# Attention and routed experts on one core: ScalarE's order of work at step 0 of a turn

## The chip, the core and the metric

The kernel runs on one core of one Trainium2 chip. The metric is the device time of that core in microseconds. A core has five engines that run their own instruction streams and meet only at semaphores: TensorE (PE; its weight loads are shown apart as PEld), VectorE (DVE), ScalarE (ACT), GpSimd (POOL) and SyncE (SP), which issues most DMAs.

## What is computed

The reference, cut to what matters here (b = 8 batches, n = 1024 tokens, dim = 128, 8 heads of 64, one shared k and v):

```python
h = _layernorm(x) * (1 + ca) + sa
xn = layer_norm(h, norm_g)
q = xn @ Wq; k, v = split(xn @ Wkv)
q = l2norm(q * 16) * 4; k = l2norm(k) * 4
attn = softmax(einsum('bhid,bjd->bhij', q, k))
out = einsum('bhij,bjd->bhid', attn, v) ... @ Wout
x = x + ga * layer_norm(out, out_norm_g)
h = _layernorm(x) * (1 + cb) + sb
x = x + gb * moe(h)      # 8 experts, one chosen per token, relu squared
```

## The kernel before, in words

The 8192 tokens are 64 tiles of 128. The work has three stages: a start-up that loads and folds weights and prepares the first 8 tiles (to about 75 us), the attention (to about 1240 us), and the experts' blocks (from about 1290 us).

The attention runs in **turns**. Turn M = 8b + m belongs to batch b (b = 0 to 7) and has 8 **steps** s = 0 to 7. A step handles one piece of scores: 256 keys by 512 query columns, as a 128 x 1024 tile. Every engine walks the same turns and steps in an order that is written out by hand, in a function `macro(b, par, m)` of its own. In step s, with X = 8M + s:

- PE computes the scores of X + 2 (L1042, four matmuls) and then the product of the probabilities of X - 1 with v (L1157 and L1160, 16 matmuls in turn, called PV below). v is held as a high and a low half, and so are the probabilities: `probs` read as bf16, and `rest`.
- ACT takes the exponential of the scores of X + 2 from PSUM (L610).
- DVE computes `rest` of X, what bf16 leaves of `probs` (L842). PV of the next step waits for it.

Around this pipeline, each turn prepares the tile t = M + 8 for the next batch and finishes an earlier tile. The parts near the change:

- PE, step 0: the projection of tile t. q goes to the PSUM bank `ps_m0` (L1052) and k and v to `ps_m1` (L1054), each as a product that the profile counts as two matmuls. Then scores and PV as in each step.
- ACT, step 0: the exponential (L610), then `copy_qkv`: q from `ps_m0` to SBUF (L581), k and v from `ps_m1` (L583), and the squares of q and k (L587).
- PE, step 1: the output projection (L1086) writes `ps_m0` again and the transposition of `h2` (L1095) writes `ps_m1`. So L1086 waits for the copy of q and L1095 for that of k and v. Then scores and PV.
- ACT, step 1: the copy of a finished attention output, `o_raw`, out of `ps_o` (L636), then a copy of `h2T` (L641) and the step's exponential.
- DVE, step 1: `rest` (L842), then the reciprocal of the row sums (L850), which needs `o_raw`, then the sums of the squares (L743, L745), which need ACT's squares.
- POOL, step 1: `o_sum` from `o_raw` (L479), then the rsqrt of the norms (L474), for which ACT (v, L595) and DVE (q and k, L752) wait in step 3.

The projections run in turns 0 to 55 only (t < 64); the output projection L1086 runs from turn 5 on. Every four turns the tokens of four tiles are routed to experts: DVE does that in step 7 of the turns with m mod 4 = 1 and in step 4 of those with m mod 4 = 2, and PE adds five small matmuls in step 3 of the latter. Turns 8 to 55 are the body of a loop that holds two batches, run three times.

The waits that matter, of PE at step 1 and of PE's PV:

```python
wait(pe, s_qcp, upto(t + 1, NT))      # before L1086
wait(pe, s_kvcp, upto(t + 1, NT))     # before L1095
wait(pe, s_ocp, 2 * M + s1 // 4)      # before the PV that starts a new ps_o
wait(pe, s_rest, X)                   # before every PV
```

Of the kernel before, what the change touches and what calls it, by code (L numbers as in the profile page):

```python
# [24 lines left out]
def build(nc, x, norm_g, wq, wkv, wout, out_g, router, fc, proj, c, wmod, out):  # L25
    NB, N, D = x.shape
    H = 8
    INNER = wq.shape[1]
    DH = INNER // H
    E, _, HID = fc.shape  # L30
    TB = N // P
    NT = NB * TB
# [22 lines left out]
    with ExitStack() as ctx:  # L55
# [220 lines left out]
        def wait(eng, s, v):  # L276

            if not isinstance(v, int) or v > 0:
                eng.wait_ge(s, v)

        def known(v, lo, hi):

            return not isinstance(v, int) or lo <= v < hi
# [10 lines left out]
        def sweep(eng, macro):  # L294

            for m in range(TB):
                macro(0, 0, m)
            with eng.Fori(0, NB // 2 - 1) as i:
                for par in (1, 0):
                    for m in range(TB):  # L300
                        macro(eng.snap(2 * i + (2 - par)), par, m)
            for m in range(TB):
                macro(NB - 1, 1, m)
            for m in range(HT + 3):
                macro(NB, 0, m)
# [5 lines left out]
        def group_of(b, m):  # L311

            return 2 * b - 2 if m < 5 else 2 * b - 1
# [244 lines left out]
        @block.scalar  # L558
        def _(act):
            a = nc.scalar  # L560
            act.wait_ge(s_c, 16)
            a.activation(silu_T[:], c_T[:], ACT.Exp, scale=-1.0).then_inc(s_silu, 1)
            act.wait_ge(s_modmm, 1)
            a.copy(modc[:].rearrange("b (a n) -> b a n", a=2), ps_s[0:NB, 0, :, 0:3 * D]).then_inc(s_modcp, 1)
            act.wait_ge(s_cw, 1)
            a.copy(wq_sb[:], ps_s[:, 1, 0, :])
            a.copy(wkv_sb[:], ps_s[:, 1, 1, 0:2 * DH]).then_inc(s_wf, 1)
            act.wait_ge(s_rT, 1)
            a.copy(routerT[:], ps_m1[:, 0:E]).then_inc(s_rcp, 1)

            def copy_hTa(t):
                wait(act, s_ja, t + 1)
                wait(act, s_jkv, t)
                a.copy(hT_a[:], ps_m0[:, 0:P]).then_inc(s_hT, 1)

            def copy_qkv(t, k):

                wait(act, s_jq, t + 1)
                wait(act, s_qn, t - 1)
                wait(act, s_vst, t - 1)  # L580
                a.copy(qkv[:, k, 0:INNER], ps_m0[:, 0:INNER]).then_inc(s_qcp, 1)  # L581
                wait(act, s_jkv, t + 1)
                a.copy(qkv[:, k, INNER:INNER + 2 * DH], ps_m1[:, 0:2 * DH]).then_inc(s_kvcp, 1)  # L583
                wait(act, s_kvcp, t + 1)
                wait(act, s_qcp, t + 1)
                wait(act, s_ss, t)
                a.activation(sq[:], qkv[:, k, 0:NQK * DH], ACT.Square, scale=0.25).then_inc(s_sq, 1)  # L587

            def high_v(t, k, par, m, v_free):

                wait(act, s_rq, t + 1)
                wait(act, s_kvcp, t + 1)
                wait(act, s_pv, v_free)
                wait(act, s_ones, 1)
                a.activation(v_hl[:, par, m, 0:DH], qkv[:, k, NQK * DH:(NQK + 1) * DH], ACT.Copy,  # L595
                             scale=rq[:, NQK:NQK + 1]).then_inc(s_vhi, 1)

            def high_parts(t):

                wait(act, s_qn, t + 1)  # L600
                wait(act, s_qkT, 32 * t)
                qn3 = qn[:].rearrange("p (h d) -> p h d", d=DH)
                a.copy(qs[:, 0:NQK, 0:DH], qn3)
                a.copy(qs[:, H, DH:2 * DH], qn3[:, H, :]).then_inc(s_hi, 1)

            def exp_scores(X, k):

                wait(act, s_scores, X + LOOK + 1)
                wait(act, s_pv, X + LOOK - RING + 1)
                a.activation(probs[:, k % RING, :], ps_s[:, k % 2, :, :].rearrange("p k n -> p (k n)"),  # L610
                             ACT.Exp).then_inc(s_exp, 1)

            for t in range(TB + 1):
                copy_hTa(t)
                if t >= 1:
                    high_v(t - 1, (t - 1) % 2, 0, t - 1, 0)
                if t < TB:
                    copy_qkv(t, t % 2)
                if t >= 1:
                    high_parts(t - 1)  # L620
            for k in range(LOOK):
                exp_scores(k - LOOK, k)

            def macro(b, par, m):
                M = b * TB + m
                ta, t, r, r1, r2 = M + 9, M + 8, M - 4, M - 5, M - 6
                for s in range(NS):
                    X = M * NS + s

                    if s in (1, 5):  # L630
                        U = 2 * M - 1 if s == 1 else 2 * M
                        if known(M - (s == 1), 0, NT):
                            wait(act, s_pv, 4 * (U + 1))
                            wait(act, s_onorm, U - 1)
                            um = 1 if s == 1 else 0
                            a.copy(o_raw[:, um, :, :].rearrange("p (k t) d -> p k (t d)", k=2),  # L636
                                   ps_o[:, :, 0:2 * VC]).then_inc(s_ocp, 1)
                    if s == 1 and known(r2, 0, NT):
                        wait(act, s_jh, r2 + 1)
                        wait(act, s_jl, r2)  # L640
                        a.copy(h2T[:], ps_m1[:, 0:P]).then_inc(s_h2T, 1)  # L641
                    if s == 2 and known(r1, 0, NT):
                        wait(act, s_jy, r1 + 1)
                        wait(act, s_yn, r1)
                        a.copy(y_o[:], ps_m0[:, 0:D]).then_inc(s_y, 1)
                    if s == 3 and known(t, 0, NT):
                        high_v(t, m % 2, 1 - par, m, NS * TB * b)
                    if s == 4 and known(r2, 0, NT):
                        k = (m - 6) % GT
                        wait(act, s_jl, r2 + 1)  # L650
                        if k == 0:
                            wait(act, s_ch, group_of(b, m) + 1)
                        a.copy(lg[:, k, :], ps_m1[:, 0:E]).then_inc(s_lg, 1)
                    if s == 4 and isinstance(b, int) and b == 0:
                        wait(act, s_pj, m + 1)
                        a.copy(pj_hl[:, m, :, 0, :], ps_m0[:].rearrange("p (j d) -> p j d", j=HC)).then_inc(s_pjc, 1)
                    if s == 4 and known(t, 0, NT):
                        high_parts(t)
                    if s == 6 and known(r, 0, NT):
                        wait(act, s_jo, r + 1)  # L660
                        wait(act, s_jy, r)
                        a.copy(oT[:], ps_m1[:].rearrange("p (j n) -> p j n", n=P)).then_inc(s_oT, 1)
                    if known(X + LOOK, 0, NT * NS):
                        exp_scores(X, (s + LOOK) % NS)
                    if s == 6 and known(ta, 0, NT):
                        copy_hTa(ta)
                    if s == 0 and known(t, 0, NT):
                        copy_qkv(t, m % 2)

            sweep(act, macro)  # L670

            def copy_hT(j, k):
                wait(act, f_T, j + 1)
                wait(act, f_F, j - 1)
                wait(act, f_hL, j - 1)
                a.copy(hT[:, k % 2, :], ps_o[:, k % 2, 0:P]).then_inc(f_hT, 1)

            def do_relu(j, k):
                wait(act, f_F, j + 1)
                wait(act, f_sq, j - 1)  # L680
                a.activation(relu[:, k % 2, :], ps_s[:, 0, k % 2, :], ACT.Relu).then_inc(f_rl, 1)

            def square(j, k):
                wait(act, f_rl, j + 1)
                wait(act, f_D, j - 1)
                wait(act, f_gL, j - 1)
                a.activation(act2[:, k % 2, :], relu[:, k % 2, :], ACT.Square).then_inc(f_sq, 1)

            run_blocks(act, (copy_hT, 3), (do_relu, UP_AHEAD), (square, UP_AHEAD))
# [559 lines left out]
```

## Time and profile before

| | |
|---|---|
| median of 3 runs | 1487.92 us (1487.08 to 1490.17) |
| the profiled execution: its time | 1490.59 us |
| its span, first to last instruction | 1488.5 us |
| PE busy | 1320.8 us (89%) |
| DVE busy | 1252.6 us (84%) |
| ACT busy | 917.2 us (62%) |
| POOL busy | 798.9 us (54%) |
| mean granted TensorE clock | 0.951 |

The profile page describes one execution. Busy time is the union of an engine's instructions; a PE that is busy is not PE at its peak, since matmuls overlap. In the timeline, a row gives the start, the duration, the engine, the line and the operation, and, in brackets, how long the engine had been idle before it and which instruction ended that.

### The profile page before, as it was taken

Reading aid. Unit: us, or ns where it says so; the run is one execution under the profiler, and the core shown is the slowest. Engines: PE = TensorE matmul, PEld = TensorE weight load, DVE = VectorE, ACT = ScalarE, POOL = GpSimd, SP = SyncE. Lnnn points to the kernel's source line nnn. Section 1 sums busy time; section 2 is a strip of 40 time slices with the busy share of each in tenths; the row PEclk is TensorE's granted clock in tenths of the full one; section 3 lists DMA queues with packets and bytes.
Section 4 is the critical chain, followed back from the end, with each engine's and each line's share of the span. In section 5 each row is a group of like instructions: output and inputs, shape, how many; then the busy total and the mean of one; then the engine's idle time right before and its main releaser. Section 6 shows DMA issues by size and latency. Waiting matters only on the chain. (4 is left out here: it accounts for less than half of the span.)

```text
span 1488.5 us, 41245 instructions
## 1 busy us (share of the span) xinstructions
PE 1320.8 (89%) x13443; PEld 972.6 (65%) x13444; DVE 1252.6 (84%) x2806; ACT 917.2 (62%) x1575; POOL 798.9 (54%) x652
## 2 busy tenths in 40 slices
PE   3588999999999999999999999999999997389886
PEld 1256677676766666767676667666767775377775
DVE  4689899989898979898989798989898886477776
ACT  2366666666666666766666667666666663155554
POOL 3444465656565646565656465656564655143333
PEclk6599999999999999999999999999999998599998
DMA  2322221212121212121212111212120101333331
GB/s 55 60 61 54 54 58 35 56 30 52 35 60 30 53 29 54 31 53 35 56 30 57 29 51 34 52 35 56 30 58 18 34 19 37 122 107 98 98 102 53
DMA packets 138375, 77.19 MB, mean 52 GB/s; under 512 B 93721, under 2 KB 131758, under 8 KB 138176
## 3 DMA queue, kind: packets, MB, share of 16 engines
q1 hardware_dynamic: 131520, 57.58, 17.0%
q0 software_dynamic: 6656, 17.12, 3.2%
q8 instruction: 105, 1.72, 0.5%
q14 instruction: 94, 0.77, 0.2%
HBM read 34.96 MB, written 19.25 MB: 36 GB/s over the span
## 5 line engine op out<-in xcount | busy, mean ns | idle before, releaser
L610 ACT ACTIVATE probs<-ps_s 128x1024 f32<-128x1024 f32 x512 | 524.5, 1025 | 340.3 <-PE ps_s L1042 331.0
L842 DVE TENSOR_TENSOR rest<-probs 128x1024 bf16<-128x1024 f32 x512 | 639.8, 1252 | 13.9 <-issue 6.8
L1042 PE MATMUL ps_s<-q_T,k_T 128*128 128x512 f16 x2048 | 529.6, 381 | 4.5 <-DMA q_T<-qs 3.3
L1157 PE MATMUL ps_o<-v_hl,probs 128*128 128x129 bf16 x4096 | 521.4, 220 | 12.9 <-DVE rest L842 7.1
L1160 PE MATMUL ps_o<-v_hl,rest 128*128 128x129 bf16 x4096 | 521.0, 220 | 0.2 <-issue 0.2
L1157 PEld LDWEIGHTS ps_o<-v_hl,probs 128*128 128x128 bf16 x4096 | 399.1, 98 | 93.6 <-DVE rest L842 30.0
L1160 PEld LDWEIGHTS ps_o<-v_hl,rest 128*128 128x128 bf16 x4096 | 401.4, 98 | 52.2 <-issue 0.8
L479 POOL TENSOR_TENSOR o_sum<-o_raw 128x256 f32<-128x256 f32 x128 | 132.9, 1038 | 321.1 <-ACT o_raw L636 320.5
L1042 PEld LDWEIGHTS ps_s<-q_T,k_T 128*128 128x128 f16 x2048 | 192.1, 100 | 131.1 <-issue 4.6
L474 POOL TENSOR_TENSOR rq<-zz,power 128x10 f32<-128x10 f32 x64 | 179.0, 2797 | 56.3 <-DVE zz L745 56.3
L459 POOL DMA_INDIRECT out_dram<-qkv,tok_i x72 | 70.7, 982 | 127.4 <-DVE qkv L1006 123.3
L459 POOL DMA_INDIRECT routed_rows<-pay,dest_i x64 | 101.9, 1593 | 66.4 <-issue 66.4
L485 POOL TENSOR_TENSOR o_all<-o_sum,o_rin 128x256 f32<-128x256 f32 x128 | 130.2, 1017 | 6.2 <-POOL o_sum L479 0.9
L517 POOL TENSOR_TENSOR rs<-zz,power 128x1 f32<-128x1 f32 x64 | 80.7, 1261 | 71.9 <-DVE zz L713 70.6
L1086 PE MATMUL ps_m<-wout_sb,oT 128*128 128x128 f32 x512 | 75.2, 292 | 46.5 <-ACT qkv L581 43.8
L470 POOL TENSOR_TENSOR rs<-ve,power 128x2 f32<-128x2 f32 (+1 forms) x78 | 87.4, 1120 | 32.4 <-DVE ve L713 31.6
L1086 PEld LDWEIGHTS ps_m<-wout_sb,oT 128*128 128x128 f32 x512 | 64.6, 198 | 55.6 <-issue 51.6
L1052 PE MATMUL ps_m<-wq_sb,hT_a 128*128 128x512 f32 x128 | 77.6, 691 | 8.0 <-issue 5.1
L636 ACT COPY o_raw<-ps_o 128x516 f32<-128x516 f32 x128 | 74.0, 578 | 2.7 <-PE ps_o L1160 2.7
L1219 PE MATMUL ps_m<-pj_hl,o_all 128*128 x288 | 70.7, 284 | 1.1 <-DVE rest L990 1.0
L850 DVE RECIPROCAL o_rin<-o_raw 128x4 f32<-128x4 f32 x128 | 22.1, 173 | 57.3 <-ACT o_raw L636 56.9
L752 DVE TENSOR_TENSOR qn<-qkv,rq 128x576 f32<-128x576 f32 x64 | 69.3, 1083 | 0.8 <-POOL rq L474 0.7
(162 smaller groups left out, 1879.9 us busy)
## 6 DMA issues: line engine op xcount, KB each, us to landing
probs<-routed_rows SPq DMA_DIRECT2D x72, 194.0 KB, 2.4
x_in<-in_L_attn_x_dram SPq DMA_DIRECT2D x66, 64.0 KB, 1.9
x_res<-in_L_attn_x_dram SPq DMA_DIRECT2D x64, 64.0 KB, 1.8
pay<-mod_rows SPq DMA_DIRECT2D x64, 64.0 KB, 3.0
pj_in<-n_L_ffn_expert_proj_dram SPq DMA_DIRECT2D x8, 256.0 KB, 4.0
fc_sb<-in_L_ffn_expert_fc_dram SPq DMA_DIRECT2D x8, 256.0 KB, 4.0
routed_rows<-filler SPq DMA_DIRECT2D x8, 194.0 KB, 3.3
rows_f<-mod_rows SPq DMA_DIRECT2D x8, 192.0 KB, 3.2
```

Source lines behind the costliest of these rows:

```text
L459: return g.indirect_dma_start(dst, bass.IndirectOffsetOnAxis(ap=idx, axis=0), src, None, **bounds)
L470: g.tensor_tensor(rs_1[:, both], ve_1[:, both], power[:, both], ALU.pow).then_inc(s_r1, 1)
L474: g.tensor_tensor(rq[:], zz[:, 0:NQK + 1], power[:, 0:NQK + 1], ALU.pow).then_inc(s_rq, 1)
L479: g.tensor_tensor(o_sum[:], o_raw[:, um, :, 0:DH], o_raw[:, um, :, DH:2 * DH], ALU.add).then_inc(s_osum, 1)
L485: g.tensor_tensor(o_all[:, uh, :, hh * DH:(hh + 1) * DH], o_sum[:], o_rin[:, um, :].rearrange("p (t o) -> p t o", o=1).broadcast_to([P, HT ...
L517: g.tensor_tensor(rs_3[:], zz[:, NQK + 1:NQK + 2], power[:, 0:1], ALU.pow).then_inc(s_r3, 1)
L610: a.activation(probs[:, k % RING, :], ps_s[:, k % 2, :, :].rearrange("p k n -> p (k n)"), ACT.Exp).then_inc(s_exp, 1)
L842: v.tensor_tensor(rest[:, s % RING, :], pr, top(pr), ALU.subtract).then_inc(s_rest, 1)
L1042: last = te.matmul(ps_s[:, s2 % 2, jc, :], k_T[:, kp, part, ch * P:(ch + 1) * P], q_T[:, kp, half, h, :], start=(part == 0), stop=(part == 1))
L1086: last = te.matmul(ps_m0[:, 0:D], oT[:, j, :], wout_sb[:, j, :], start=(j == 0), stop=(j == INNER // P - 1))
L1157: te.matmul(o, top(probs[:, s1 % RING, :])[:, cols_], vv, start=(jj == 0 and jc == 0 and it % 2 == 0), stop=False, skip_group_check=True)
L1160: last = te.matmul(o, rest[:, s1 % RING, cols_], vv, start=False, stop=(jj == 3 and jc == 1), skip_group_check=True)
```

## The change

On ACT, at step 0 of a turn, the order exponential, copy of q, copy of k and v, squares becomes copy of q, copy of k and v, exponential, squares. The squares move into a function of their own, with the waits they had. The start-up calls both functions one after the other, as before. No instruction is added or removed, and PE, DVE, POOL and SP keep their order.

```diff
                 a.copy(qkv[:, k, 0:INNER], ps_m0[:, 0:INNER]).then_inc(s_qcp, 1)
                 wait(act, s_jkv, t + 1)
                 a.copy(qkv[:, k, INNER:INNER + 2 * DH], ps_m1[:, 0:2 * DH]).then_inc(s_kvcp, 1)
+
+            def square_qk(t, k):
+
                 wait(act, s_kvcp, t + 1)
                 wait(act, s_qcp, t + 1)
                 wait(act, s_ss, t)
...
                 if t < TB:
                     copy_qkv(t, t % 2)
+                    square_qk(t, t % 2)
...
+                    if s == 0 and known(t, 0, NT):
+                        copy_qkv(t, m % 2)
                     if known(X + LOOK, 0, NT * NS):
                         exp_scores(X, (s + LOOK) % NS)
                     if s == 6 and known(ta, 0, NT):
                         copy_hTa(ta)
                     if s == 0 and known(t, 0, NT):
-                        copy_qkv(t, m % 2)
+                        square_qk(t, m % 2)
```

ACT at step 0 and the start of step 1, before, with the semaphores each instruction waits for (`probs<-ps_s` is the exponential, `qkv<-ps_m` the two copies, `sq<-qkv` the squares, `o_raw<-ps_o` the first work of step 1):

```order
L279 REGISTER_ALU [waits scores_ready]
L610 ACTIVATE probs<-ps_s 128x1024 [waits pv_done]
L279 REGISTER_ALU
L279 REGISTER_ALU [waits q_projected]
L581 COPY qkv<-ps_m 128x512 [waits v_staged,qn_ready]
L583 COPY qkv<-ps_m 128x128 [waits kv_projected]
L279 REGISTER_ALU [waits q_copied,kv_copied]
L587 ACTIVATE sq<-qkv 128x576 [waits norms_squared]
L279 ISA
L279 REGISTER_ALU [waits pv_done]
L636 COPY o_raw<-ps_o 128x516 [waits o_normed]
```

and the same place with the change (lines behind the new function are three or more higher):

```order
L279 REGISTER_ALU [waits q_projected]
L581 COPY qkv<-ps_m 128x512 [waits v_staged,qn_ready]
L583 COPY qkv<-ps_m 128x128 [waits kv_projected]
L279 ISA
L279 REGISTER_ALU [waits scores_ready]
L613 ACTIVATE probs<-ps_s 128x1024 [waits pv_done]
L279 REGISTER_ALU [waits q_copied,kv_copied]
L590 ACTIVATE sq<-qkv 128x576 [waits norms_squared]
L279 ISA
L279 REGISTER_ALU [waits pv_done]
L640 COPY o_raw<-ps_o 128x516 [waits o_normed]
```

The wait for the scores, and the exponential behind it, now stand behind both copies; the squares and the copy of `o_raw` stay behind the exponential.

PE at the start of step 1, where the copy of q is waited for, before:

```order
L1086 MATMUL ps_m<-wout_sb,oT 128x128 [waits q_copied,oT_ready]
L1086 MATMUL ps_m<-wout_sb,oT 128x128 x3
L1095 MATMUL ps_m<-ident,pay 128x128 [waits h2_ready,kv_copied]
L279 REGISTER_ALU
L1042 MATMUL ps_s<-q_T,k_T 128x512 [waits exp_done]
```

and with the change:

```order
L1092 MATMUL ps_m<-wout_sb,oT 128x128 [waits q_copied,oT_ready]
L1092 MATMUL ps_m<-wout_sb,oT 128x128 x3
L1101 MATMUL ps_m<-ident,pay 128x128 [waits h2_ready,kv_copied]
L279 REGISTER_ALU
L1048 MATMUL ps_s<-q_T,k_T 128x512 [waits exp_done]
```

Nothing moved here but the line numbers.

## Rows read from the trace of the kernel before

**Rows 1.** Stretches: window, length; busy us (count) of PE, PEld, DVE, ACT, POOL; clock, DMA
```profile
500.00:700.00 200.00, 186.89 (x1922) 137.27 (x1923) 178.78 (x374) 133.57 (x222) 120.26 (x88) 0.99 0.20 45
1100.00:1240.00 140.00, 139.15 (x1550) 106.13 (x1548) 120.13 (x220) 91.12 (x131) 82.88 (x65) 1.00 0.10 30
```

**Rows 2.** Waits, whole span: who waited for whom, us in total, times, longest
```profile
PE ps_m L1086 <- ACT qkv L581: 43.8, 51, 1.5
...
DVE o_rin L850 <- ACT o_raw L636: 56.9, 57, 1.9
```

**Rows 3.** Timeline of ACT, step 0 and start of step 1, turn 29
```profile
618.09 1.03 ACT L610 ACTIVATE probs<-ps_s 128x1024 f32<-128x1024 f32 x1 [1.96 <-PE ps_s L1042]
619.01 0.58 ACT L581 COPY qkv<-ps_m 128x512 f32<-128x512 f32 x1
619.48 0.28 ACT L583 COPY qkv<-ps_m 128x128 f32<-128x128 f32 x1
619.79 0.68 ACT L587 ACTIVATE sq<-qkv 128x576 f32<-128x576 f32 x1
620.38 0.57 ACT L636 COPY o_raw<-ps_o 128x516 f32<-128x516 f32 x1
```

**Rows 4.** Timeline of PE, step 7 of turn 28 to step 1 of turn 29
```profile
614.90 0.22 PE L1157 MATMUL ps_o<-v_hl,probs 128*128 128x129 bf16 x1
...
615.81 1.08 PE L1052 MATMUL ps_m<-wq_sb,hT_a 128*128 128x512 f32 x2
...
616.95 1.03 PE L1042 MATMUL ps_s<-q_T,k_T 128*128 128x512 f16 x4
...
618.66 0.22 PE L1160 MATMUL ps_o<-v_hl,rest 128*128 128x129 bf16 x1
619.73 1.13 PE L1086 MATMUL ps_m<-wout_sb,oT 128*128 128x128 f32 x8 [0.85 <-ACT qkv L581]
...
620.81 0.38 PE L1042 MATMUL ps_s<-q_T,k_T 128*128 128x512 f16 x1
```

**Rows 5.** Timeline of PE, a late turn without projection: last PV, then scores
```profile
1133.08 0.22 PE L1160 MATMUL ps_o<-v_hl,rest 128*128 128x129 bf16 x1
...
1134.19 0.59 PE L1042 MATMUL ps_s<-q_T,k_T 128*128 128x512 f16 x2
```

**Rows 6.** Timeline of DVE, turn 28 (m mod 4 = 0), then 29
```profile
602.93 0.18 DVE L850 RECIPROCAL o_rin<-o_raw 128x4 f32<-128x4 f32 x1 [1.80 <-ACT o_raw L636]
...
613.61 1.21 DVE L842 TENSOR_TENSOR rest<-probs 128x1024 bf16<-128x1024 f32 x1
...
621.08 0.18 DVE L850 RECIPROCAL o_rin<-o_raw 128x4 f32<-128x4 f32 x1 [1.17 <-ACT o_raw L636]
```

**Rows 7.** Timeline of DVE, turns 30 and 31 (m mod 4 = 2, 3)
```profile
639.38 0.18 DVE L850 RECIPROCAL o_rin<-o_raw 128x4 f32<-128x4 f32 x1 [0.22 <-ACT o_raw L636]
...
658.10 0.18 DVE L850 RECIPROCAL o_rin<-o_raw 128x4 f32<-128x4 f32 x1 [0.34 <-ACT o_raw L636]
...
667.96 1.21 DVE L842 TENSOR_TENSOR rest<-probs 128x1024 bf16<-128x1024 f32 x1
```

**Rows 8.** Timeline of PE, first PV of step 7, turn 31
```profile
670.07 0.22 PE L1157 MATMUL ps_o<-v_hl,probs 128*128 128x129 bf16 x1
```

**Rows 9.** Waits in 95 to 245 us, turns 1 to 8
```profile
DVE o_rin L850 <- ACT o_raw L636: 9.3, 8, 1.9
```

**Rows 10.** Timeline of POOL, `o_sum` in turns 26 and 30
```profile
565.93 0.84 POOL L479 TENSOR_TENSOR o_sum<-o_raw 128x256 f32<-128x256 f32 x1 [3.64 <-ACT o_raw L636]
...
652.72 0.74 POOL L479 TENSOR_TENSOR o_sum<-o_raw 128x256 f32<-128x256 f32 x1
```

**Rows 11.** Timeline of DVE, the `rest` beside each of those two
```profile
564.97 1.21 DVE L842 TENSOR_TENSOR rest<-probs 128x1024 bf16<-128x1024 f32 x1
...
652.86 1.69 DVE L842 TENSOR_TENSOR rest<-probs 128x1024 bf16<-128x1024 f32 x1
```

**Rows 12.** `rest` (L842), whole span: duration ns min/median/max
```profile
L842 DVE TENSOR_TENSOR rest<-probs x512: 1193/1216/2056, 75.6 to 1240.2; 128x1024 bf16<-128x1024 f32 x171
```

## The prediction, made blind
> **What bounds the kernel now.** I read the stretches first, then the waits, then one turn on the timeline of ACT, PE and DVE. In the middle of the attention PE is busy for 187 of 200 us and DVE for 179; in the late turns without a projection PE is busy for 139 of 140 us [rows 1]. So PE sets the pace, DVE is close behind, and a middle turn has something for PE to lose. The waits name it: 51 times PE waited for the copy of q before L1086, 43.8 us in all; and 57 times DVE waited for the copy of `o_raw` before L850, 56.9 us in all [rows 2]. The granted clock is 0.99 to 1.00 in both stretches, the upper level of 2.4 GHz, so it explains no part of this.
>
> Turn 29 shows how it comes about. ACT was idle for 1.96 us, until 618.09, because the scores of step 0 were not there yet [rows 3]. The product for q had started at 615.81 and ended 1.08 us later, at 616.89 [rows 4]. Its copy started at 619.01 only, behind the exponential, and ended at 619.59; PE, through with its PV of step 0, stood for 0.85 us and began L1086 at 619.73 [rows 3, 4]. The copy could have been made in ACT's idle time.
>
> **The change, part by part.**
>
> *Copies first.* Scores that end at 617.98 released the exponential at 618.09, 0.11 us later [rows 3, 4]. With the same delay the copy of q starts at 617.00. The distance from the start of the copy of q to that of k and v is 0.47 us, and the second takes 0.28 us [rows 3]: done at 617.75. The product for k and v starts before the scores do at 616.95 [rows 4], so it is there in time. The exponential starts at 618.09 as before, with 0.34 us to spare. I cost the copies at nothing; if the idle time did not cover them, the price would be at most their 0.78 us (619.79 less 619.01) on the exponential, whose `rest` DVE takes up only two steps later.
>
> *L1086 without its wait.* In turn 29 PE needs 2.15 us from the last PV of step 0 (618.66) to the scores of step 1 (620.81); in a late turn that has no wait there, 1.11 us (1133.08 to 1134.19) [rows 4, 5]. So PE alone could gain **1.04 us** per turn, more than the 0.85 us shown, since its matmuls overlap again.
>
> *Squares and `o_raw`.* Behind the exponential only the squares are left before the copy of `o_raw`. The exponential passes to the next instruction after 0.92 us (618.09 to 619.01), the squares after 0.59 (619.79 to 620.38) [rows 3]: the copy of `o_raw` starts at 619.60 in place of 620.38, **0.78 us** earlier.
>
> *What is late next: DVE.* Of the 1.04 us, PE keeps only what DVE lets it. In turn 28 L850 starts at 602.93, and from there to the `rest` of step 6 DVE shows no wait that counts; this `rest` ends at 614.82 and the PV of step 7, which needs it, starts at 614.90 [rows 4, 6]. That chain has no slack. So PE gains in a turn what L850 gains, unless that `rest` was early. L850 gains the 0.78 us, or less where DVE comes to it late: then only what it waited before. Routing makes this differ in a group of four turns:
>
> - m mod 4 = 0 (turn 28): L850 waited 1.80 us [rows 6]. Gain 0.78; PE stands for the other 0.26 us at step 7, a new wait.
> - m mod 4 = 1 (turn 29): L850 waited 1.17 us [rows 6]. Gain 0.78.
> - m mod 4 = 2 (turn 30): DVE comes out of the routing and waited only 0.22 us [rows 7]; other turns of this kind waited less, down to nothing. Gain 0 to 0.22, I take 0.1.
> - m mod 4 = 3 (turn 31): L850 waited 0.34 us [rows 7], but its `rest` of step 6 ends at 669.17 and PV starts at 670.07, so 0.9 us of slack [rows 7, 8]. 0.34 + 0.9 is more than 1.04. Gain 1.04; the next turn's L850 has 1.8 us in hand and absorbs the rest.
>
> Sum of a group: 0.78 + 0.78 + 0.1 + 1.04 = 2.7 us. Turns 9 to 56 are 12 groups, but turn 56 (m mod 4 = 0) has no projection: 12 x 2.7 - 0.8 = 31.6 us.
>
> *Turns 1 to 8.* L850 waited eight times, 9.3 us in all, longest 1.9 [rows 9]. Four of the eight are 1.9 long and gain 0.78 each, 3.1 us; the other four share 1.7 us and are shorter than 0.78 each, and gain it all. Together 4.8 us. In turns 1 to 4 there is no L1086; there the first PV of step 1 waits for `o_raw`.
>
> *L1095.* It writes `ps_m1`, and its wait for the copy of k and v is gone too. It also needs `h2` from DVE. Where DVE is late (m mod 4 = 2) PE may now meet that wait; it is shorter than the time that PE then loses at step 7 anyway. Cost nothing.
>
> *POOL's L479 and the shared reads.* `o_raw` lands 0.78 us earlier, so in the last two kinds of turn L479 is released while DVE is in its `rest` of step 1. The rows show two cases. In turn 26 L479 was released while a `rest` ran (564.97 to 566.18): `rest` took its usual 1.21 us and L479 0.84. In turn 30 L479 began at 652.72 and a `rest` 0.14 us later took 1.69 us [rows 10, 11]. Here it is the first case, so I take 0. The other end is 0.48 us (1.69 less 1.21) in two turns of each group: 12 x 2 x 0.48 = 11.5 us, which would bring 1487.9 - 36.4 + 11.5 = 1463. The Trainium skill says in SBUF — State Buffer, section "Who interferes with whom", that a DVE instruction with two SBUF inputs and a GpSimd instruction that reads SBUF exclude each other, and that issue order decides who is blocked; by that rule `rest`, which has started first, loses nothing, and both pairs of rows agree with it.
>
> *Gain in sum:* 31.6 + 4.8 = 36.4 us. The profiled execution took 1490.59 us and would take 1454; it stands 2.7 us above the median of 1487.92, and from the median the sum gives 1451.5. Start-up and the experts' stage do not change.
>
> **The rivals.**
>
> 1. *DVE does not hold PE back.* If the chain to step 7 had hidden slack, each of the 51 turns with L1086 would gain 1.04 us: 53 us, and turns 1 to 4 another 3: 1432 us. For it: only the end of `rest` and the start of PV speak for the coupling. Against it: 0.08 us between them in turn 28, and DVE's 179 us of 200.
> 2. *DVE eats more.* If the turns with m mod 4 = 2 and 3 gain nothing, because a late DVE in one makes the next late as well, a group gains 1.56: 12 x 1.56 - 0.8 + 4.8 = 22.7 us, 1465 us.
> 3. *Slower: `rest` gets stretched.* L479 and L485 on POOL now run earlier against DVE's work. The longest `rest` took 2056 ns against a median of 1216, so 0.84 us more [rows 12]. If one `rest` between L850 and step 6 were hit so in each turn, DVE would carry 0.84 us more per turn, or 3.36 per group, against a gain of 2.7: 12 x 0.66 = 8 us slower, and in turns 1 to 8 another 6.7 - 4.8 = 2: 1498 us. It decides from 0.67 us of stretch per turn. For it: `rest` does stretch. Against it: after L850 both engines start from the same event as before, so their phases in the chain stay.
> 4. *The change does nothing.* If something else held the copies until the scores are there, the time would stay at 1488. The copies' other waits (`v_staged`, `qn_ready` of the turn before) belong to step 5 and earlier, so this is unlikely.
>
> **How the numbers follow.** The forecast has 0.72, rival 1 0.05, rival 2 0.15, rival 3 0.04, rival 4 0.04. The forecast's own range is 30 to 42 us of gain, 1446 to 1458 us: the 0.1 of m mod 4 = 2 and the 1.04 of m mod 4 = 3 are its unsure terms. To reach the stretched case of 1463 and rival 2 the range goes up to 1466; rival 1 at 1432 is left out, and the low end is 1443 for gains between it and the forecast. A measurement of this kernel can tell about 0.2%, 3 us, from no change. Faster takes the forecast, rivals 1 and 2: 0.92. Same is rival 4, 0.04; slower is rival 3, 0.04.
>
> **What would show it right or wrong.** Right: the wait of L1086 for the copy of q gone or near nothing; the copy of q starting about 1.2 us after the product for q, and the exponential of step 0 still 2.28 us behind that product's start; the 56.9 us of L850's waits down to about 20; a new wait of 0.2 to 0.3 us for `rest` at step 7 in turns with m mod 4 = 0 and 1, and about 0.9 with 2; turns with m mod 4 = 0 and 1 shorter by 0.8 us, those with 3 by 1.0, those with 2 hardly. Wrong: a wait for L842 at other steps, more `rest` instructions above 1.3 us, or an exponential at step 0 that starts later. If PE's waits vanish and no wait for `rest` comes, rival 1 holds.

## The result, and the profile after

| | before | with the change |
|---|---|---|
| median | 1488.36 us (4 runs, 1487.08 to 1490.17) | 1453.08 us (4 runs, 1452.56 to 1456.52) |
| ratio | | 0.9767, 95% interval 0.9749 to 0.9785 |
| profiled execution: time, span | 1490.59, 1488.5 us | 1452.56, 1449.9 us |
| PE, DVE, ACT busy | 89%, 84%, 62% | 91%, 86%, 63% |

The kernel is 35.3 us faster by the medians; 36.4 was forecast. The same work is done in less time, so every engine's share rises. The stretches answer to [rows 1]:

```profile
500.00:700.00 200.00, 193.96 (x2010) 141.15 (x2008) 186.33 (x400) 138.41 (x234) 123.71 (x87) 1.00 0.19 44
```

PE is now busy for 194 of 200 us, DVE for 186. The granted clock of this stretch was 0.99 and is 1.00. The waits of the whole span after the change answer to [rows 2] (who waited for whom: us, times, longest):

```profile
ACT qkv L581 <- PE ps_m L1058: 79.4, 63, 4.5
...
DVE o_rin L856 <- ACT o_raw L640: 25.3, 37, 1.1
...
PE ps_o L1163 <- DVE rest L848: 8.0, 21, 0.9
```

PE's 43.8 us for the copy of q are gone: no such wait is left. In its place ACT waits for the product (L1058), which is idle time that it had anyway. DVE's waits for `o_raw` fell from 56.9 to 25.3 us. (L1058 and L1060 are the projections, L1092 the output projection, L1048 the scores, L1163 and L1166 PV, L848 `rest`, L856 the reciprocal, L590 the squares, L640 the copy of `o_raw`.)

ACT at step 0 of turn 29, on the timeline after, answers to [rows 3]:

```profile
597.32 0.59 ACT L581 COPY qkv<-ps_m 128x512 f32<-128x512 f32 x1 [1.04 <-PE ps_m L1058]
597.80 0.27 ACT L583 COPY qkv<-ps_m 128x128 f32<-128x128 f32 x1
598.48 1.02 ACT L613 ACTIVATE probs<-ps_s 128x1024 f32<-128x1024 f32 x1 [0.41 <-PE ps_s L1048]
599.40 0.68 ACT L590 ACTIVATE sq<-qkv 128x576 f32<-128x576 f32 x1
599.98 0.58 ACT L640 COPY o_raw<-ps_o 128x516 f32<-128x516 f32 x1
```

and PE in the same place to [rows 4]:

```profile
595.29 0.23 PE L1163 MATMUL ps_o<-v_hl,probs 128*128 128x129 bf16 x1
...
596.21 1.08 PE L1058 MATMUL ps_m<-wq_sb,hT_a 128*128 128x512 f32 x2
...
599.06 0.22 PE L1166 MATMUL ps_o<-v_hl,rest 128*128 128x129 bf16 x1
...
599.11 1.11 PE L1092 MATMUL ps_m<-wout_sb,oT 128*128 128x128 f32 x8
...
600.17 1.03 PE L1048 MATMUL ps_s<-q_T,k_T 128*128 128x512 f16 x4
```

The product for q starts at 596.21; its copy 1.11 us later; the exponential 2.27 us after 596.21, as before (618.09 less 615.81 was 2.28), with ACT idle for 0.41 us ahead of it. The copy of `o_raw` starts at +3.77 where it was at +4.57. From the last PV of step 0 to the scores of step 1 PE takes 1.11 us (599.06 to 600.17) where it took 2.15. Each piece moved as forecast.

DVE after the change, turns 28 to 31, answers to [rows 6, 7]; L848 here is the `rest` of step 6 of turn 28:

```profile
583.33 0.18 DVE L856 RECIPROCAL o_rin<-o_raw 128x4 f32<-128x4 f32 x1 [0.69 <-ACT o_raw L640]
...
594.02 1.21 DVE L848 TENSOR_TENSOR rest<-probs 128x1024 bf16<-128x1024 f32 x1
...
600.68 0.18 DVE L856 RECIPROCAL o_rin<-o_raw 128x4 f32<-128x4 f32 x1 [0.37 <-ACT o_raw L640]
...
618.69 0.17 DVE L856 RECIPROCAL o_rin<-o_raw 128x4 f32<-128x4 f32 x1
...
636.95 0.17 DVE L856 RECIPROCAL o_rin<-o_raw 128x4 f32<-128x4 f32 x1
```

The waits of 1.80, 1.17, 0.22 and 0.34 us became 0.69, 0.37, none and none. The `rest` of step 6 ends at 595.23 and PV starts at 595.29: still the same coupling. PE's stand there lies between its matmuls and hardly shows as idle (0.07 us in this turn). The distance from the scores of step 7 to the PV behind them shows it better. Before (PV: 614.90, in [rows 4]) and after (PV: 595.29, above) the scores are:

```profile
614.04 1.03 PE L1042 MATMUL ps_s<-q_T,k_T 128*128 128x512 f16 x4
```

```profile
594.19 1.03 PE L1048 MATMUL ps_s<-q_T,k_T 128*128 128x512 f16 x4
```

That is 0.86 us before and 1.10 us after, so PE now stands for 0.24 us where 0.26 was forecast; at the seven other steps of turn 28 the distance is 0.86 or 0.87 us in both kernels. The length of the turn shows the same. The starts of the product for q give that length. Before, turns 28, 30, 31 and 32 (that of turn 29, 615.81, is in [rows 4]):

```profile
597.66 0.65 PE L1052 MATMUL ps_m<-wq_sb,hT_a 128*128 128x512 f32 x1
...
633.96 0.65 PE L1052 MATMUL ps_m<-wq_sb,hT_a 128*128 128x512 f32 x1
...
652.84 0.65 PE L1052 MATMUL ps_m<-wq_sb,hT_a 128*128 128x512 f32 x1
...
670.98 0.65 PE L1052 MATMUL ps_m<-wq_sb,hT_a 128*128 128x512 f32 x1
```

and after, turns 28, 30, 31 and 32 (turn 29: 596.21, above):

```profile
578.85 0.65 PE L1058 MATMUL ps_m<-wq_sb,hT_a 128*128 128x512 f32 x1
...
613.56 0.65 PE L1058 MATMUL ps_m<-wq_sb,hT_a 128*128 128x512 f32 x1
...
632.11 0.65 PE L1058 MATMUL ps_m<-wq_sb,hT_a 128*128 128x512 f32 x1
...
649.48 0.65 PE L1058 MATMUL ps_m<-wq_sb,hT_a 128*128 128x512 f32 x1
```

| turn, m mod 4 | before | after | gain | forecast |
|---|---|---|---|---|
| 28, 0 | 18.15 | 17.36 | 0.79 | 0.78 |
| 29, 1 | 18.15 | 17.35 | 0.80 | 0.78 |
| 30, 2 | 18.88 | 18.55 | 0.33 | 0.1 |
| 31, 3 | 18.14 | 17.37 | 0.77 | 1.04 |
| group | 73.32 | 70.63 | 2.69 | 2.7 |

This group is as forecast, but the last two terms are each off, in opposite directions. It is also one of the better groups: turn 30 gained more than most of its kind, and between turns 9 and 54, without the loop's seams, the four kinds gained 0.82, 0.79, 0.16 and 0.77 us in the mean, 2.54 us in all.

### The profile page after: what moved, and what is told of

It is laid out like the page before. It is cut to its first block, busy times and chain, and to the rows that moved or that the text cites. A ratio compares the mean times of both kernels' runs of the same rounds, so it can differ in the third digit from the quotient of the medians.

```text
span 1449.9 us, 41245 instructions
## 1 busy us (share of the span) xinstructions
PE 1321.5 (91%) x13443; PEld 966.8 (67%) x13444; DVE 1250.0 (86%) x2806; ACT 910.0 (63%) x1575; POOL 812.8 (56%) x652
## 3 DMA queue, kind: packets, MB, share of 16 engines
q0 software_dynamic: 6656, 17.12, 3.3%
## 4 chain that ended last, share of the span: by engine, by line
PE 53%; DVE 21%; issue 16%; ACT 3%; POOL 3%; DMA 1%; DVEq 1%; SPq 1%; POOLq 0%; ACTq 0%
PE ps_s L1048 15%; PE ps_o L1163 9%; PE ps_o L1166 8%; DVE rest L848 7%; PE ps_m L1225 5%; PE ps_m L1058 4%; PE ps_s L1209 3%; PE ps_m L1092 2%; PE ps_s L1211 2%; DVE qs L772 2%; DVE qs L773 2%; DVE v_hl L765 1%; DVE st L711 1%; DVEq L279 1%; DVE ss L749 1%
## 5 line engine op out<-in xcount | busy, mean ns | idle before, releaser
L848 DVE TENSOR_TENSOR rest<-probs 128x1024 bf16<-128x1024 f32 x512 | 639.8, 1252 | 13.0 <-issue 9.8
L1163 PE MATMUL ps_o<-v_hl,probs 128*128 128x129 bf16 x4096 | 521.1, 220 | 14.9 <-DVE rest L848 8.0
L1048 PE MATMUL ps_s<-q_T,k_T 128*128 128x512 f16 x2048 | 527.4, 380 | 4.9 <-DMA q_T<-qs 3.3
L1166 PE MATMUL ps_o<-v_hl,rest 128*128 128x129 bf16 x4096 | 520.2, 220 | 1.5 <-issue 1.5
L1163 PEld LDWEIGHTS ps_o<-v_hl,probs 128*128 128x128 bf16 x4096 | 397.7, 98 | 111.4 <-DVE rest L848 39.3
L1166 PEld LDWEIGHTS ps_o<-v_hl,rest 128*128 128x128 bf16 x4096 | 401.1, 98 | 46.7 <-issue 0.3
L479 POOL TENSOR_TENSOR o_sum<-o_raw 128x256 f32<-128x256 f32 x128 | 147.3, 1151 | 269.6 <-ACT o_raw L640 269.0
L1048 PEld LDWEIGHTS ps_s<-q_T,k_T 128*128 128x128 f16 x2048 | 189.7, 100 | 130.5 <-issue 3.9
L581 ACT COPY qkv<-ps_m 128x512 f32<-128x512 f32 x64 | 37.5, 586 | 79.4 <-PE ps_m L1058 79.4
L1058 PE MATMUL ps_m<-wq_sb,hT_a 128*128 128x512 f32 x128 | 76.9, 685 | 8.6 <-issue 5.8
L1092 PE MATMUL ps_m<-wout_sb,oT 128*128 128x128 f32 x512 | 74.8, 291 | 2.7 <-ACT oT L666 2.7
L640 ACT COPY o_raw<-ps_o 128x516 f32<-128x516 f32 x128 | 74.5, 582 | 3.0 <-PE ps_o L1166 2.9
L1092 PEld LDWEIGHTS ps_m<-wout_sb,oT 128*128 128x128 f32 x512 | 65.4, 200 | 6.1 <-ACT oT L666 4.1
```

The source lines that it names most:

```text
L479: g.tensor_tensor(o_sum[:], o_raw[:, um, :, 0:DH], o_raw[:, um, :, DH:2 * DH], ALU.add).then_inc(s_osum, 1)
L848: v.tensor_tensor(rest[:, s % RING, :], pr, top(pr), ALU.subtract).then_inc(s_rest, 1)
L1048: last = te.matmul(ps_s[:, s2 % 2, jc, :], k_T[:, kp, part, ch * P:(ch + 1) * P], q_T[:, kp, half, h, :], start=(part == 0), stop=(part == 1))
L1058: te.matmul(ps_m0[:, 0:INNER], hT_a[:], wq_sb[:], start=True, stop=True).then_inc(s_jq, 1)
L1092: last = te.matmul(ps_m0[:, 0:D], oT[:, j, :], wout_sb[:, j, :], start=(j == 0), stop=(j == INNER // P - 1))
L1163: te.matmul(o, top(probs[:, s1 % RING, :])[:, cols_], vv, start=(jj == 0 and jc == 0 and it % 2 == 0), stop=False, skip_group_check=True)
```

## The experiments

Theory A is that of the prediction: PE keeps what the chain from `o_raw` over DVE's L850 to the `rest` of step 6 lets it keep. The kernels below all start from the change, except where it is said. Times are medians. The kernel before, run again beside them, had 1488.35 us with the first four experiments, 1490.7 with the next four and 1491.27 with the last, so a difference of 2 us between medians of different groups shows nothing by itself; the ratios are each to the kernel before of the same group. Where a kind of turn is given a length, it is the mean between turns 9 and 54 of the profiled execution, without the seams of the loop.

**Only the copy of q first.**

```diff
+            def square_qk(t, k):
                 wait(act, s_jkv, t + 1)
                 a.copy(qkv[:, k, INNER:INNER + 2 * DH], ps_m1[:, 0:2 * DH]).then_inc(s_kvcp, 1)
-            def square_qk(t, k):
```

> Only the copy of q goes ahead of the exponential; the copy of k and v stays behind it, before the squares. Theory A (PE keeps what DVE's chain from the arrival of o_raw lets it keep): L1086 loses its wait just as with the whole change, but o_raw comes only 0.47 us earlier (the distance between the two copies) in place of 0.78. Turns with m mod 4 = 0 and 1 gain 0.47 us each, the others as with the whole change (about 0.3 and 0.8), so some 0.6 us less per group of four than the whole change, and 1.2 us less in turns 1 to 8: about 1461 us. Rival B (the gain is PE's wait for the copy of q and nothing else): the same as the whole change, 1453 us.

Measured: 1465.46 us, ratio to before 0.9843 (0.9826 to 0.9859). L1086 loses its whole wait here as well, but 12 us of the gain are missing. In the middle turns those with m mod 4 = 0 and 1 take 17.7 us on the mean (0.3 more than with the change), the others the same as with it. The size is that of theory A: 0.31 us is what the copy of q alone leaves unmoved of the 0.78. The time is 4 us above the 1461 forecast. The profile shows 1.7 us more than with the change before turn 1 begins, and at the loop's seams about 1.8 more than the copy accounts for, two places whose length varies from kernel to kernel without following the edits.

**`o_raw` held back.** ScalarE makes an extra copy of 128 x 768 elements into a tile that nothing reads.

```diff
+        junk = sb("junk", [P, 6 * D])
...
+                    if s == 1 and known(t, 0, NT):
+                        a.copy(junk[:], wmod_sb[:])
                     if s in (1, 5):
```

> The whole change, plus a copy of 128 x 768 elements on ScalarE between the squares and the copy of o_raw, in every turn that projects; it writes a tile that nothing reads. By the durations of the trace (0.47 us from one start to the next for 512 columns, 0.59 for 576, 0.92 for 1024) it moves o_raw back by about 0.75 us, to where it was before the change, while L1086 keeps its early copy of q. Theory A: turns with m mod 4 = 0 and 1 lose their gain, those with 2 as well; only those with 3 keep some of it (0.4 to 0.9 us), so 1476 to 1484 us, with waits of PE for rest at step 7 of about 1 us. Rival B: L1086 still does not wait, so the time stays near 1453 us.

Measured: 1480.53 us, ratio 0.9943 (0.9927 to 0.996). Its timeline of ACT in turn 29:

```profile
612.71 0.59 ACT L582 COPY qkv<-ps_m 128x512 f32<-128x512 f32 x1 [1.10 <-PE ps_m L1061]
613.19 0.27 ACT L584 COPY qkv<-ps_m 128x128 f32<-128x128 f32 x1
613.87 1.02 ACT L614 ACTIVATE probs<-ps_s 128x1024 f32<-128x1024 f32 x1 [0.41 <-PE ps_s L1051]
614.79 0.68 ACT L591 ACTIVATE sq<-qkv 128x576 f32<-128x576 f32 x1
615.37 0.82 ACT L636 COPY junk<-wmod_sb 128x768 f32<-128x768 f32 x1
616.09 0.59 ACT L643 COPY o_raw<-ps_o 128x516 f32<-128x516 f32 x1
```

and, of the same run, DVE, and PE's waits in the whole span:

```profile
616.80 0.18 DVE L859 RECIPROCAL o_rin<-o_raw 128x4 f32<-128x4 f32 x1 [1.09 <-ACT o_raw L643]
```

```profile
PE ps_o L1166 <- ACT o_raw L643: 12.0, 44, 1.1
PE ps_o L1166 <- DVE rest L851: 8.6, 21, 0.9
```

(In this run L1166 is the first product of PV and L859 the reciprocal.) The copy of q is as early as with the change and PE never waits for it, yet 27 of the 35 us are gone, with 0.72 us of delay of `o_raw` (615.37 to 616.09). Turns with m mod 4 = 0 and 1 take 18.1 us (18.2 before, 17.4 with the change), those with 3 17.8. The wait of the reciprocal is back at 1.09 us (1.17 before). So releasing PE alone is worth 8 us; the rest of the gain needs `o_raw` early as well.

By which way it needs it, this run does not separate. PE's PV of steps 1 and 5 need `o_raw` themselves. In turn 29 the distance from the scores to PV, 0.86 us where nothing holds PE, is 1.17 us at step 1, 1.20 at step 5 and 1.15 at step 7. The wait of about 1 us that was forecast for step 7 is thus split over three places, and only the last of them is for `rest`.

**The same load elsewhere**, the control: the same copy at the end of step 7.

```diff
+        junk = sb("junk", [P, 6 * D])
...
+                    if s == 7 and known(t, 0, NT):
+                        a.copy(junk[:], wmod_sb[:])
                     if s == 0 and known(t, 0, NT):
                         square_qk(t, m % 2)
```

> The control to the run with o_raw held: the same 128 x 768 copy on ScalarE, 56 times, but at the end of step 7, where ScalarE stands idle until the product for q is there. Theory A (only what lies between the exponential of step 0 and o_raw counts): 1453 us, within 3 us of the change. Rival E (any 42 us more on ScalarE slows the kernel, for instance by its load on memory ports): 1460 us or more, near the 1480.5 us of the other run.

Measured: 1453.84 us, ratio 0.9752 (0.9733 to 0.977). The change alone has 1453.08. ACT:

```profile
597.88 0.82 ACT L675 COPY junk<-wmod_sb 128x768 f32<-128x768 f32 x1
599.02 0.58 ACT L582 COPY qkv<-ps_m 128x512 f32<-128x512 f32 x1 [0.31 <-PE ps_m L1061]
```

The copy eats 0.7 of the 1.04 us of ACT's idle time and nothing else. So the load itself is free there, and what counted in the other run was its place between the squares and `o_raw`.

**Norms first on DVE**, with the change and without it. In step 1 the sums of the squares go ahead of the reciprocal.

```diff
+                    if s == 1 and known(t, 0, NT):
+                        squared_norms(t)
                     if s in (1, 5):
...
                             v.reciprocal(o_rin[:, um, :], o_raw[:, um, :, 2 * DH]).then_inc(s_orin, 1)
...
-                    if s == 1 and known(t, 0, NT):
-                        squared_norms(t)
                     if s == 2 and cols(ta, r1):
```

> The whole change, and on VectorE at step 1 the sums of the squares (two instructions) ahead of the reciprocal of the row sums, so that VectorE does not stand for o_raw with that work in hand. Theory A: in turns with m mod 4 = 0 and 1 VectorE reaches the rest of step 2 about 0.45 us earlier, PE loses its 0.26 us stand at step 7 in each, and turns with 2 gain 0.2 us because VectorE comes to them earlier: 0.74 us per group of four, 9 us, and about 1.5 us in turns 1 to 8: 1443 us. Rival B (PE is bound by itself now, VectorE's waits cost nothing): 1453 us.

> The kernel before, with VectorE's sums of the squares ahead of the reciprocal, as in the run beside this one, but without the change on ScalarE. Theory A: in turns with m mod 4 = 0, 1 and 3 PE is held by the copy of q, and VectorE's earlier chain gives nothing; only the turns with 2 gain, up to 0.6 us each: 1480 to 1484 us. Rival C (VectorE alone was the bound all along, and the copy of q was no bound of its own): VectorE gets about 0.5 us in each turn that waited for o_raw, and the time falls by 15 us or more, to 1473 or less.

Measured: with the change 1444.89 us, ratio 0.9707 (0.969 to 0.9723), 8.2 us below the change; without it 1486.26 us, ratio 0.9983 (0.9972 to 0.9994), 2.1 us below before. The same edit is worth four times as much on top of the change. The second figure is a miss: 1480 to 1484 us was forecast. The turns with m mod 4 = 2 gained 0.24 us where up to 0.6 was allowed, and the other kinds take 18.15 us, no less than before, as forecast. DVE and PE of the run with the change, end of turn 28 (the first `rest` is that of step 6):

```profile
591.45 1.21 DVE L848 TENSOR_TENSOR rest<-probs 128x1024 bf16<-128x1024 f32 x1
...
596.53 1.22 DVE L848 TENSOR_TENSOR rest<-probs 128x1024 bf16<-128x1024 f32 x1
597.66 0.75 DVE L749 TENSOR_REDUCE ss<-sq 128x9 f32<-128x576 f32 x1
598.45 0.52 DVE L751 SCALAR_TENSOR_TENSOR zz<-clamp,zz,ss 128x9 f32<-128x9 f32 x1
598.89 0.17 DVE L858 RECIPROCAL o_rin<-o_raw 128x4 f32<-128x4 f32 x1
```

```profile
592.80 0.22 PE L1163 MATMUL ps_o<-v_hl,probs 128*128 128x129 bf16 x1
```

DVE no longer stands before the reciprocal. `rest` ends at 592.66, PV starts at 592.80: 0.14 us apart, where the coupled turns have 0.06. The scores ahead of it start at 591.93, so the distance to PV is back at 0.87 us, from 1.10 with the change alone: the stand for `rest` is gone, by an edit that touches DVE's order and nothing else. Turns with m mod 4 = 0 and 1 now take 17.11 us. That is 18.15 less the whole 1.04 us that the prediction gave as PE's own gain, and no later edit brought these turns below it: here PE bounds itself. Without the change the same turns stay at 18.15, held by the copy of q. So before the change there were two bounds of nearly the same length in these turns, and the edit on either side alone is cut short by the other.

**Later casts on ScalarE.** After the change turn 31 lost 0.27 us somewhere. Its timeline of ACT, then of PE, in step 4 and 5:

```profile
642.63 0.67 ACT L606 CAST qs<-qn 128x576 f16<-128x576 f32 x1 [0.24 <-DVE qn L758]
643.21 0.24 ACT L607 CAST qs<-qn 128x64 f16<-128x64 f32 x1
643.35 1.02 ACT L613 ACTIVATE probs<-ps_s 128x1024 f32<-128x1024 f32 x1
644.27 0.58 ACT L640 COPY o_raw<-ps_o 128x516 f32<-128x516 f32 x1
```

```profile
644.90 0.23 PE L1163 MATMUL ps_o<-v_hl,probs 128*128 128x129 bf16 x1
```

The casts wait for DVE's `qn`, which is late in these turns; the exponential and `o_raw` stand behind them; `o_raw` is done at 644.85 and PE's PV of step 5 starts at 644.90, 1.05 us behind its scores in place of 0.86. Before the change there was room: in the same turn `o_raw` was done at 666.04 and PV started at 666.42. The edit moves the casts behind `o_raw`:

```diff
                                    ps_o[:, :, 0:2 * VC]).then_inc(s_ocp, 1)
+                    if s == 5 and known(t, 0, NT):
+                        high_parts(t)
...
-                    if s == 4 and known(t, 0, NT):
-                        high_parts(t)
```

> The whole change, and on ScalarE the two casts of the normed q and k (high parts) move from step 4, ahead of the exponential, to step 5, behind the copy of o_raw. In turns with m mod 4 = 3 the profile after the change shows PE's PV of step 5 some 0.25 us late, released by the copy of o_raw; my reading is that a late VectorE holds the casts, they hold ScalarE's exponential and o_raw behind them, and these hold PE. Theory A: with the casts behind o_raw that wait goes and these turns shorten by about 0.2 us, the others hardly: 12 x 0.2 = 2.4 us, about 1450.5 us. Rival D (the 0.25 us comes from VectorE's rest in some other way): 1453 us, unchanged. If the later casts hold up VectorE's low parts in step 5, it gets slower: over 1456 us.

> Norms first on VectorE together with the later casts on ScalarE. Theory A: the same 0.2 us in turns with m mod 4 = 3 on top of the run with norms first (1444.9 us): about 1442.5 us. Rival D: 1444.9 us.

Measured: 1451.24 us, ratio 0.9739 (0.9722 to 0.9755), and with norms first 1443.42 us, ratio 0.9688 (0.9672 to 0.9704). Both are below their partners, by 1.8 and 1.5 us, which the medians alone hardly settle. The turns do: those with m mod 4 = 3 take 17.17 us in both in place of 17.38 and 17.33, and no other kind moved. The 0.27 us were this wait, but for 0.06.

**Interleaved routing.** On top of norms first. DVE's chain in turns with m mod 4 = 2 in a new order:

```diff
-                            dve.wait_ge(s_pl, 3 * grp + 1).then_inc(s_dgo, 1)
-                            v.tensor_tensor(place_c[:], place[:], chosen16[:], ALU.mult)
...
+                        if route:
+                            dve.wait_ge(s_pl, 3 * grp + 1).then_inc(s_dgo, 1)
+                            v.tensor_tensor(place_c[:], place[:], chosen16[:], ALU.mult)
...
+                        if route:
+                            dve.wait_ge(s_pl, 3 * grp + 2).then_inc(s_dgo, 1)
+                            v.tensor_reduce(dest[:], place_c[:], AX_X, ALU.add).then_inc(s_pl, 1)
```

The order was `place`, `c_sum`, wait, `place_c`, `counted`, wait, `dest`, wait, `dest_i`, and then the centering of x, `yg` and `make_h`. Now the centering of x, `yg` and `make_h` each stand ahead of one of the three waits.

> Norms first, and in step 4 of turns with m mod 4 = 2 VectorE's chain of routing instructions, each of which waits about 0.15 us for the one before, is interleaved with the other work of that step (L730, L893, L737 and L900), so that three such waits vanish. Theory A (these turns are bound by VectorE's chain): they shorten by 0.4 us, 12 x 0.4 = 5 us below the 1444.9 us of norms first: 1440 us. Rival F (they are bound by something else, PE's five small matmuls or the destinations that PE waits for): 1445 us.

Measured: 1437.11 us, ratio 0.9638 (0.9619 to 0.9656), 7.8 us below norms first. These turns fell from 18.53 to 17.78 us, 0.75 in place of the 0.4 forecast. So they were bound by DVE's chain; the forecast counted the three idle gaps but not that an instruction behind a wait also loses its overlap with the one before it.

**All three.**

> The change with norms first, casts behind o_raw and the interleaved routing together. Theory A: turns with m mod 4 = 3 shorten by the 0.15 to 0.2 us that the later casts brought in both runs that had them, on top of the interleaved routing: 1437.1 less 2, about 1435 us. If the effects do not add: 1437 us.

Measured: 1434.68 us, ratio to before 0.9635 (0.9615 to 0.9655), 18.4 us below the median of the change. The ratio does not set it apart from the run without the later casts (0.9638). The turns do: they take 17.12, 17.11, 17.78 and 17.17 us, a group 69.2 (69.3 without the later casts, 70.8 with the change, 73.3 before), and the only kind that moved is the one with m mod 4 = 3, from 17.33 us.

## Why the prediction was right

*Copies first: right.* The copy of q started 1.11 us after its product (forecast 1.19), and the exponential stayed where it was.

*L1086, 1.04 us of PE's own gain: right.* 1.11 us between the last PV and the scores, and turns of 17.11 us once DVE was out of the way.

*Squares and `o_raw`, 0.78 us: right*, at 0.80. That this term, and not PE's, sets the gain of turns with m mod 4 = 0 and 1 was the step on which most hung. Two runs show that the gain hangs on `o_raw`: `o_raw` held back (27 us lost with PE released) and the control (nothing lost by the same load). That it hangs on it over DVE's chain is shown by norms first, where only DVE's order was changed and the 0.24 us that PE stood at step 7 came free.

*m mod 4 = 2, "Gain 0 to 0.22, I take 0.1": mis-sized.* The twelve turns of this kind from 10 to 54 gained 0.16 us in the mean, and they fall into three sorts. In turns 14, 30 and 46 L850 had waited 0.22 us, and they gained 0.32 or 0.33. In turn 30 L850 started at +5.42 in the turn before the change (639.38 less 633.96) and at +5.13 after (618.69 less 613.56): 0.29, that is the 0.22 of wait and 0.07 more, because without a wait an instruction starts before the one ahead of it has ended (`rest` ended at 618.77). In six turns (18, 22, 34, 38, 50, 54) the profile lists no wait, yet they gained 0.17 or 0.18. There `rest` ended at +5.21 and L850 started at +5.26 or +5.27, just as in the turns that did wait for `o_raw`; after the change it starts at +5.13. A wait too short to be listed had cost 0.14 us. In turns 10, 26 and 42 DVE came later still, L850 had its overlap already, and nothing was gained. So the prediction took a listed wait for the whole cost of a wait.

*m mod 4 = 3, "Gain 1.04": mis-sized.* It was 0.77. This is the step of the forecast that failed by most. The prediction looked for the `rest` of step 6 alone and found its 0.9 us of slack. The chain from a late DVE has a second way to PE, over `qn`, ScalarE's casts, the exponential and `o_raw` of step 5, and that one bound first. The runs with later casts showed it: 0.21 and 0.16 us came back, by the casts' place alone.

*Turns 9 to 56, 31.6 us:* 31.4 measured, from the scores of turn 9 to those of turn 57. The terms do not cancel by themselves. Against the forecast, the turns with m mod 4 = 3 outside the seams are 2.7 us short, those with 2 have 0.75 us more and those with 0 and 1 together 0.5 more, and turn 56, put at nothing, lost 0.3. What closed the gap are the loop's seams (turns 23 and 24, 39 and 40): they gained 5.2 us where 3.6 was forecast. Their length follows no edit, so that the sum came out within 0.2 us is in part luck. *Turns 1 to 8, 4.8 us:* 5.4. The rest of the 38.6 us between the two spans lies outside the turns named: 0.4 in turn 0, 0.2 before it and 1.2 behind turn 57, which the change does not touch.

*POOL and the shared reads, 0 us: right.* The `rest` instructions took 639.8 us in all before and after, with the same mean of 1252 ns. L479 grew from 1038 to 1151 ns in the mean. In turn 30 it starts at 618.07, while a `rest` runs (617.56 to 618.77), and takes 1.30 us, where it took 0.73 in turn 29; that `rest` keeps its 1.21 us. So it is POOL that waits. The Trainium skill says in SBUF — State Buffer, section "Who interferes with whom", that issue order decides who blocks, and for this order the trace agrees.

*The rivals.* "DVE does not hold PE back" (1432 us) is ruled out by norms first: an edit on DVE alone brought 8.2 us on top of the change. The run with `o_raw` held would not rule it out, since PE waits there for `o_raw` itself too. "DVE eats more" (1465 us) was a part of the truth in turns with m mod 4 = 3, at 0.27 us. "`rest` gets stretched" did not happen.

Of the marks set in advance, the waits of L850 came down to 25.3 us, not about 20. The new wait for `rest` at step 7 does not stand in the list of waits, since matmuls overlap (those of PV take 0.22 us each and start 0.06 us apart); only 0.07 us of idle shows in turn 28, and the distance from scores to PV or the turn's length had to be read. In turn 30 about 0.9 us was to appear there. The distance is 1.28 us at step 7, 0.42 above the free 0.86, before the change as well as after.

## What to carry to other kernels

Where a wait of the bounding engine goes, ask what else the same edit moves, and follow every chain from there back to that engine: the gain here was the smaller of its own freedom and what each of these chains moved. Two engines that are busy for nearly the same share (PE 89%, DVE 84%) can hide two bounds in one place, so an edit that was worthless (norms first alone, 2 us) is worth trying again after the other bound is gone (8 us). Add a dummy load at the disputed place, and the same load at another, before believing that a wait is the bound, and ask whether the disputed place has more than one way to the bounding engine.

## What was not expected of the hardware

An idle gap in the profile understates a dependent instruction's cost. On DVE an instruction that needs no wait starts some 0.07 to 0.1 us before the end of the one ahead of it; behind a wait it does not (`rest` above ended at 597.75, the next instruction had started at 597.66). Three waits shown as 0.15 us each were worth 0.75 us together, and a wait too short to be shown 0.14. On PE it is 1.04 us for a wait shown as 0.85.

The turns at the seams of the loop are longer, and not equally so: the two turns from 23 to 25 took 41.5 us before, and between 38.8 and 42.5 us in the other kernels' profiles, without an order that follows the edits. Two turns of the same kinds between the seams take 36.4 us before and 34.8 after. Why is open; no run tried it. It is one reason why differences of 1 or 2 us were read from the turns between, and not from the medians.
